# The last block's scan attention and adapters: one transpose a piece with tables added on DVE, the residual folded into a ScalarE scale, and unread products on TensorE in two places

## The edit

- The scan's pieces 0 and 1: instead of eight products of the rows with the identity and two of the tables, TensorE makes four transposes into one bank (both pieces together, in one place of its order), and VectorE adds each of the two tables from that bank into the exponents' tiles; ScalarE's exponentials then work in place. Pieces 2 and 3 are as before.
- The adapters' residual: the four products a group of the identity with the scaled rows are gone. ScalarE's scaled rows now carry the gate and the rows themselves (scale gate * rstd + 1, bias -gate * mean * rstd; one small VectorE operation more a group), and VectorE's last update adds them to the gated products.
- Routing: the logits are read in place, without a copy, and four hidden products become two of double width.
- `keep_warm(pe, bank, n)` issues n products of 128 x 256 whose result nobody reads: 3 and 4 in the experts' head, 14 behind the projection of group 0.

```diff
@@ -1414,7 +1414,9 @@
         shared_first(1, 0)
         pe.wait_ge(self.th_ready, 1)
         shared_first(2, 0)
+        m.keep_warm(pe, 1, 3)
         xt.tensor(pe, 1, lambda j: m.xn_all[:, G + j, :])
+        m.keep_warm(pe, 1, 4)
         pe.wait_ge(xt.lo_ready, xt.lo_at(2))
         shared_first(0, 1)
         shared_first(1, 1)
@@ -1803,30 +1805,39 @@
         for c in range(KC):
             act.activation(self.here(self.fade[:, c, :, :]), m.ident.unsqueeze(1).broadcast_to((P, G, P)), ACT.Exp, bias=self.bounds[:, c, 0:1], scale=0.0).then_inc(self.faded, 1)
 
-    def tensor_tables(self, pe, n, start):
+    def tensor_tables(self, pe, n):
         m = self.m
         pe.wait_ge(self.tables, 1)
         for kind, bank in enumerate(self.banks(n)):
-            mm = pe.matmul(bank[:, :], m.ident, self.table[:, kind, n % KC, :].unsqueeze(1).broadcast_to((P, G, P)), start=start, stop=not start, skip_group_check=True)
-            if not start:
-                mm.then_inc(self.raw, 1)
-
-    def tensor_exponents(self, pe, n, start):
+            pe.matmul(bank[:, :], m.ident, self.table[:, kind, n % KC, :].unsqueeze(1).broadcast_to((P, G, P)), start=True, stop=False, skip_group_check=True)
+
+    def tensor_exponents(self, pe, n):
         m = self.m
         g, c = divmod(n, KC)
         pe.wait_ge(m.rows[g], self.norm.rows_at(G))
-        if n == 1:
-            pe.wait_ge(self.exps, 2)
         for bank in self.banks(n):
             for j in range(G):
-                mm = pe.matmul(bank[:, j * P:(j + 1) * P], m.xn_all[:, G * g + j, c * P:(c + 1) * P], m.ident, start=start and j == 0, stop=not start and j == G - 1, skip_group_check=True)
-            if not start:
-                mm.then_inc(self.raw, 1)
+                mm = pe.matmul(bank[:, j * P:(j + 1) * P], m.xn_all[:, G * g + j, c * P:(c + 1) * P], m.ident, start=False, stop=j == G - 1, skip_group_check=True)
+            mm.then_inc(self.raw, 1)
+
+    def tensor_rows(self, pe, n):
+        m = self.m
+        pe.wait_ge(m.rows[0], self.norm.rows_at(G))
+        pe.wait_ge(self.edges, 3 + n)
+        for j in range(G):
+            mm = pe.transpose(self.banks(n)[n][:, j * P:(j + 1) * P], m.xn_all[:, j, n * P:(n + 1) * P], m.ident)
+        mm.then_inc(self.edges, 1)
+
+    def vector_exponents(self, dve, n):
+        dve.wait_ge(self.edges, 4 + n)
+        dve.wait_ge(self.tables, 1)
+        for kind, into in enumerate((self.here(self.z[n]), self.e[n])):
+            dve.tensor_tensor(into, in_blocks(self.banks(n)[n][:, :], G), self.table[:, kind, n, :].unsqueeze(1).broadcast_to((P, G, P)), ALU.add).then_inc(self.raw, 1)
 
     def scalar_exps(self, act, n):
         for kind, into in enumerate((self.here(self.z[n]), self.e[n])):
             act.wait_ge(self.raw, 2 * n + kind + 1)
-            act.activation(into, in_blocks(self.banks(n)[kind][:, :], G), ACT.Exp).then_inc(self.exps, 1)
+            act.activation(into, into if n < KC else in_blocks(self.banks(n)[kind][:, :], G), ACT.Exp).then_inc(self.exps, 1)
 
     def vector_q(self, dve, n):
         m = self.m
@@ -1913,8 +1924,8 @@
         self.xt = per_group([P, G, KC, P])
         assert m.used["f"] <= HEAD_ONLY
         m.used["f"] = L3F_ARENA
-        self.proj = per_group([P, G, ER + E])
-        self.logits = per_group([P, G, 2 * E])
+        self.proj = per_group([P, G, ER + 2 * E])
+        self.logits = [proj[:, :, ER:ER + 2 * E] for proj in self.proj]
         self.top = per_group([P, G, 8])
         self.chosen = per_group([P, G, 8])
         self.marked = per_group([P, G, 2 * E])
@@ -1929,6 +1940,8 @@
         self.hidden_t = per_group([P, G, P])
         self.centered, self.offsets = s("centered"), s("offsets")
         self.offset = [m.sb(f"l3f_offset{g}", [P, G]) for g in range(NG)]
+        self.gain = [m.sb(f"l3f_gain{g}", [P, G]) for g in range(NG)]
+        self.minus_gate = m.sb("l3f_minus_gate", [P, 1])
         self.loaded, self.raw, self.xt_ready, self.pads = s("loaded"), s("raw"), s("xt"), s("pads")
         self.projected, self.proj_ready, self.shifted_ready, self.exp_ready = s("projected"), s("proj"), s("shifted"), s("exp")
         self.hidden_ready, self.turned, self.turned_ready, self.out_ready = s("hidden"), s("turned"), s("turned_copy"), s("out")
@@ -1964,6 +1977,7 @@
         mm.then_inc(self.centered, 1)
 
     def vector_center(self, dve):
+        self.m.step(dve.tensor_scalar(self.minus_gate[:, :], self.gate, -1.0, None, ALU.mult))
         dve.wait_ge(self.centered, 1)
         for c in range(KC):
             dve.tensor_tensor(self.W[:, c, :], self.W[:, c, :], self.m.bank[0][:, 0:self.ER + self.E], ALU.subtract).then_inc(self.centered, 1)
@@ -1997,25 +2011,24 @@
         act.wait_ge(m.group_rstd_ready[g], self.norm.turn + 1)
         act.wait_ge(self.projected, G * g + 2 * q + 2)
         for j in (2 * q, 2 * q + 1):
-            act.activation(self.proj[g][:, j, :], self.proj_bank(g, j), ACT.Copy, scale=m.group_rstd[g][:, j:j + 1]).then_inc(self.proj_ready, 1)
+            act.activation(self.proj[g][:, j, 0:self.ER + self.E], self.proj_bank(g, j), ACT.Copy, scale=m.group_rstd[g][:, j:j + 1]).then_inc(self.proj_ready, 1)
 
     def vector_offset(self, dve, g):
         m = self.m
         dve.wait_ge(m.group_rstd_ready[g], self.norm.turn + 1)
-        dve.scalar_tensor_tensor(self.offset[g][:, :], m.group_mv[g][:, :, 0], -1.0, m.group_rstd[g][:, :], ALU.mult, ALU.mult).then_inc(self.offsets, 1)
+        dve.tensor_scalar(self.gain[g][:, :], m.group_rstd[g][:, :], self.gate, 1.0, ALU.mult, ALU.add).then_inc(self.offsets, 1)
+        dve.scalar_tensor_tensor(self.offset[g][:, :], m.group_mv[g][:, :, 0], self.minus_gate[:, 0:1], m.group_rstd[g][:, :], ALU.mult, ALU.mult).then_inc(self.offsets, 1)
 
     def scalar_scale(self, act, g):
         m = self.m
-        act.wait_ge(self.offsets, g + 1)
+        act.wait_ge(self.offsets, 2 * g + 2)
         for j in range(G):
-            act.activation(m.xn_all[:, G * g + j, :], m.X[:, G * g + j, :], ACT.Identity, bias=self.offset[g][:, j:j + 1], scale=m.group_rstd[g][:, j:j + 1]).then_inc(m.rows[g], 1)
+            act.activation(m.xn_all[:, G * g + j, :], m.X[:, G * g + j, :], ACT.Identity, bias=self.offset[g][:, j:j + 1], scale=self.gain[g][:, j:j + 1]).then_inc(m.rows[g], 1)
 
     def vector_choice(self, dve, g):
         m, E, K, ER = self.m, self.E, self.K, self.ER
         dve.wait_ge(self.proj_ready, G * g + G)
         dve.wait_ge(self.pads, 2 * NG)
-        m.step(dve.tensor_copy(self.logits[g][:, :, 0:E], self.proj[g][:, :, ER:ER + E]))
-        m.wait_steps(dve)
         for j in range(G):
             m.step(dve.max(self.top[g][:, j, :], self.logits[g][:, j, :]))
         m.wait_steps(dve)
@@ -2043,10 +2056,11 @@
         m.wait_steps(dve)
         m.step(dve.tensor_tensor(self.weight[g][:, :, :], self.kept[g][:, :, :], self.inv[g][:, :].unsqueeze(2).broadcast_to((P, G, E)), ALU.mult))
         m.wait_steps(dve)
-        for j in range(G):
-            spread = self.weight[g][:, j, :].unsqueeze(2).broadcast_to((P, E, R))
-            down = self.proj[g][:, j, 0:ER].rearrange("p (e r) -> p e r", e=E)
-            dve.tensor_tensor(self.hidden[g][:, j, :].rearrange("p (e r) -> p e r", e=E), down, spread, ALU.mult).then_inc(self.hidden_ready, 1)
+        for q in range(G // 2):
+            two = slice(2 * q, 2 * q + 2)
+            spread = self.weight[g][:, two, :].unsqueeze(3).broadcast_to((P, 2, E, R))
+            down = self.proj[g][:, two, 0:ER].rearrange("p j (e r) -> p j e r", e=E)
+            dve.tensor_tensor(self.hidden[g][:, two, :].rearrange("p j (e r) -> p j e r", e=E), down, spread, ALU.mult).then_inc(self.hidden_ready, 2)
 
     def tensor_hidden(self, pe, g):
         pe.wait_ge(self.xt_ready, 2 * NG)
@@ -2060,24 +2074,18 @@
             act.wait_ge(self.turned, G * g + j + 1)
             act.activation(self.hidden_t[g][:, j, :], self.turn_bank(j), ACT.Copy).then_inc(self.turned_ready, 1)
 
-    def tensor_residual(self, pe, g, free, count):
-        m = self.m
-        pe.wait_ge(free, count)
-        pe.wait_ge(m.rows[g], self.norm.rows_at(G))
-        for j in range(G):
-            pe.matmul(self.half(self.out_bank(g), j, D), m.ident, m.xn_all[:, G * g + j, :], start=j % 2 == 0, stop=False, skip_group_check=True)
-
     def tensor_out(self, pe, g):
         for j in range(G):
             pe.wait_ge(self.turned_ready, G * g + j + 1)
-            pe.matmul(self.half(self.out_bank(g), j, D), self.hidden_t[g][:, j, :], self.up[:, :], start=False, stop=True, skip_group_check=True).then_inc(self.out_ready, 1)
+            pe.matmul(self.half(self.out_bank(g), j, D), self.hidden_t[g][:, j, :], self.up[:, :], start=j % 2 == 0, stop=True, skip_group_check=True).then_inc(self.out_ready, 1)
 
     def update(self, dve, g):
         m = self.m
         for q in range(G // 2):
             two = slice(G * g + 2 * q, G * g + 2 * q + 2)
             dve.wait_ge(self.out_ready, G * g + 2 * q + 2)
```

(19 more changed lines are left out.)

## The computation

```python
def _wkv(w, u, k, v):                       # block 3 attention, k = layernorm(x), v = ctx
    def step(carry, kv_t):
        p, q, o = carry
        kt, vt = kv_t
        no = jnp.maximum(o, u + kt)
        A = jnp.exp(o - no)
        E = jnp.exp(u + kt - no)
        y = (A * p + E * vt) / (A * q + E)
        ...
def _L3_ffn_ref(x, router_w, experts_down, experts_up):   # E, R, K = 8, 16, 2
    logits = jnp.einsum('bsd,ed->bse', x, router_w)
    w, idx = jax.lax.top_k(logits, K)
    w = jax.nn.softmax(w, axis=-1)
    w_full = jnp.sum(jax.nn.one_hot(idx, E_) * w[..., None], axis=2)
    h = jnp.einsum('bsd,edr->bser', x, experts_down)
    return x + jnp.einsum('bser,bse,erd->bsd', h, w_full, experts_up)
...
x = x + tanh(g_ffn[1]) * _L1_ffn_ref(_layernorm(x), ...)      # shared and routed experts
x = x + tanh(g_ffn[2]) * _L2_ffn_ref(_layernorm(x), ...)      # gated feed-forward, 6 chunks
x = x + tanh(g_xattn[3]) * _L3_xattn_ref(8, 128, 256, w, u, _layernorm(x), ctx)
x = x + tanh(g_ffn[3]) * _L3_ffn_ref(_layernorm(x), router_w, experts_down, experts_up)
```

## Baseline

| | us |
|---|---|
| median of 3 runs (lowest, highest) | 461.93 (460.38, 465.78) |
| the profiled execution, its own time | 463.08 |
| span of the profiled execution | 461.3 |
| PE busy | 409.4 (89%) |
| PEld busy | 312.6 (68%) |
| DVE busy | 329.1 (71%) |
| ACT busy | 218.7 (47%) |
| POOL busy | 149.5 (32%) |

### Its profile

The page is one execution under the profiler, slowest core; times in us unless marked ns, Lnnn a source line. Parts: engine busy times, 40 slices in busy tenths (PEclk is TensorE's granted clock), DMA queues, the critical chain, the costliest instruction groups (busy, mean ns, idle before and its releaser), DMA issues.

```text
span 461.3 us, 7215 instructions
## 1 busy us (share of the span) xinstructions
PE 409.4 (89%) x2642; PEld 312.6 (68%) x2642; DVE 329.1 (71%) x696; ACT 218.7 (47%) x372; POOL 149.5 (32%) x147
## 2 busy tenths in 40 slices
PE   3999779989998969999999998998898898997685
PEld 1556567655554547877999987987786677784564
DVE  1745779977898975257677687667666486799985
ACT  1562113367776634345666646664643432331723
POOL 0161032655774011134444454665624000001000
PEclk9999999999999997999999999999998998999859
DMA  7920000031130100012333532324100000000002
GB/s 236 359 93 14 0 1 1 2 93 48 49 96 23 70 1 23 25 50 73 106 93 91 165 100 70 88 84 129 56 7 0 0 1 1 0 1 0 1 1 92
DMA packets 16099, 27.01 MB, mean 59 GB/s; under 512 B 2432, under 2 KB 7104, under 8 KB 16064
## 3 DMA queue, kind: packets, MB, share of 16 engines
q1 hardware_dynamic: 16064, 26.55, 18.8%
HBM read 25.43 MB, written 1.05 MB: 57 GB/s over the span
## 4 chain that ended last, share of the span: by engine, by line
PE 44%; DVE 33%; issue 8%; ACT 8%; DMA 3%; POOL 2%; SPq 1%; DVEq 0%; ACTq 0%; POOLq 0%
PE banks L1102 7%; PE banks L1104 6%; PE banks L1103 6%; DVE arena_f L1345 5%; PE banks L464 3%; PE banks L485 3%; PE banks L1027 3%; DVE arena_f L878 3%; PE banks L1681 3%; ACT arena_r L1292 2%; DVE xn_all L1090 2%; DVE stats L193 2%; DVE group_stats L1074 2%; DMA arena_r<-arena_r 1%; DVE arena_f L887 1%
## 5 line engine op out<-in xcount | busy, mean ns | idle before, releaser
L1222 POOL TENSOR_TENSOR arena_r<-arena_f,arena_r 128x512 fp32r<-128x512 f32 x47 | 63.6, 1353 | 95.4 <-ACT arena_r L1240 95.3
L1102 PE MATMUL banks<-xt_hi,arena_r 128*128 128x512 f32 x148 | 64.9, 439 | 6.2 <-DVE xt_lo L259 2.7
L1348 DVE TENSOR_TENSOR arena_r<-arena_f,arena_r 128x512 fp32r<-128x512 f32 x44 | 46.5, 1056 | 33.5 <-ACT arena_r L1292 33.5
L1102 PE MATMUL banks<-arena_r 128*128 128x256 f32 x200 | 57.4, 287 | 6.2 <-DVE arena_r L1348 5.3
L1104 PE MATMUL banks<-xt_hi,arena_r 128*128 128x512 f32 x148 | 60.1, 406 | 0.0
L1103 PE MATMUL banks<-xt_lo,arena_r 128*128 128x512 f32 x148 | 60.0, 406 | 0.0
L1104 PE MATMUL banks<-arena_r 128*128 128x256 f32 x200 | 56.5, 282 | 0.0
L1103 PE MATMUL banks<-arena_r 128*128 128x256 f32 x200 | 56.4, 282 | 0.0
L1345 DVE TENSOR_TENSOR arena_f<-arena_f 128x512 f32<-128x512 f32 x44 | 38.3, 870 | 16.7 <-ACT arena_f L1287 16.7
L1102 PEld LDWEIGHTS banks<-arena_r 128*128 128x128 f32 x200 | 38.0, 190 | 11.0 <-DVE arena_r L1348 8.3
L1292 ACT ACTIVATE arena_r<-arena_f 128x512 fp32r<-128x512 f32 x44 | 27.6, 626 | 37.1 <-DVE arena_f L1345 37.1
(11 more groups left out here) (254 smaller groups left out, 792.9 us busy)
## 6 DMA issues: line engine op xcount, KB each, us to landing
arena_f<-in_l1f_w SPq DMA_DIRECT2D x47, 256.0 KB, 2.6
arena_f<-in_l1a_k SPq DMA_DIRECT2D x8, 512.0 KB, 3.6
arena_f<-in_l2f_w SPq DMA_DIRECT2D x6, 384.0 KB, 3.3
CT<-in_ctx_t SPq DMA_DIRECT2D x2, 512.0 KB, 5.8
X<-in_x SPq DMA_DIRECT2D x2, 512.0 KB, 8.3
CN<-in_ctx SPq DMA_DIRECT2D x1, 1024.0 KB, 12.5
out_x<-X SPq DMA_DIRECT2D x4, 256.0 KB, 2.2
arena_f<-in_l0a_w SPq DMA_DIRECT2D x1, 768.0 KB, 9.4
```

What stands on the lines that cost most here:

```text
L1102: pe.matmul(out, ll, rh, start=start, stop=False, skip_group_check=True)
L1222: pool.tensor_tensor(self.w_lo[load % self.PARTS][:, :], self.w[load % self.WRING][:, :], f(self.w_hi[load % self.PARTS][:, :]), ALU.subtr ...
L1348: dve.tensor_tensor(self.quarter(self.h_lo, i), self.quarter(self.gated, i), f(self.quarter(self.h_hi, i)), ALU.subtract).then_inc(self.h_ ...
```

## Forecast, written ahead of the run

Three stretches were taken to decide, each with a different limit: experts' head, feed-forward with the scan's first group, adapters. With routing, the terms summed to 6.9 us, less 1 us for the clock: 456.0 us, between 453.5 and 459.5.

## Measured

Change in run time: -1.3%.

| | us |
|---|---|
| changed kernel, median of 4 runs (lowest, highest) | 457.38 (455.33, 458.23) |
| kernel before, median of 4 runs beside it | 462.65 (460.38, 465.78) |
| ratio, 95% interval | 0.9874 [0.9844, 0.9904] |
| profiled execution, its own time and its span | 457.6, 455.8 |

A forecast was written before the change was run, and what follows sets the result against it.

The forecast's parts named there:

- Head: Experts' head: seven unread products fill TensorE's gaps, so products taking 5.5 us at clock 0.50 take half; about 2.5 us gained.
- Scan beside the feed-forward: Feed-forward with the scan's first group: VectorE sets the pace instead of TensorE; only its 0.56 and 0.70 us waits gained, 1.3 us.
- Residual: Adapters: the 1.97 us residual products and most of ScalarE's idle 2.26 us leave the end; about 2 us gained.
- If the 14 unread products hold the clock: Adapters, at the end: if so, the projection of 3.25 us halves, with the gain capped at about 1.1 us.
- the prediction's cap: Adapters' projection: the reciprocal deviation, ready at 447.5 us, limits the gain from a faster projection to about 1.1 us.
- Routing: Routing: dropping the copy saves 0.2 us, the extra small operation costs 0.15 us.
- One us taken off for the clock in TensorE's new gaps: Feed-forward gaps (about 3 us before its last chunk) and thin work near the end may lower TensorE's clock; 1 us deducted.

## Review

### Why the prediction was right, and which of its terms were off

The prediction was 456.0 us (453.5 to 459.5), faster by over 1%; 457.38 us were measured, against 462.65 before. The main cause of the gain is what the change takes off TensorE where another engine waits for it: the scan's products beside the feed-forward (2.2 us) and the adapters' residual (1.7 us), each read from the stretch around it in the trace of a kernel with that work put back. The unread products in the experts' head add 1.3 us to their stretch. With those two pieces of work taken away and no unread product anywhere, the kernel took 457.69 us against 462.49 of the kernel before, beside it. That is 0.3 us more than the changed kernel's 457.38; a gain of 1.3 us is too small to show in these medians, and stands on the traces.

That the sum came so near is in part luck. It was 6.9 us less 1 us for the clock, 5.9 us, and 5.3 us were measured; the head was put 1.1 us too high, the scan 1.2 us too low, and the last projection gained about 0.6 us instead of 1.1.

- **Head, 2.5 us predicted, 1.3 to 1.4 measured.** The step was that unread products keep the clock, and that the waited-for products behind them then take half of 5.5 us. The mechanism was right: with the seven in place the twelve products behind them ran at a granted clock of 1.00 instead of 0.50; without them it fell to 0.5 again, for the first eight, and the stretch from group 1's transposes to the first routed product was 1.27 us longer. TensorE did get its 2.5 us: the eighteen shared products of group 1 held it from 172.27 to 179.47 us before and from 174.60 to 179.26 us after, 7.20 and 4.66 us. The term was mis-sized because it did not ask who would be next. After the first six of these products ScalarE's activations and copies of the shared experts, 0.69, 0.59, 1.06, 0.70 and 1.07 us in a row, now end last, and TensorE waits 2.08 us instead of 0.95 for the first routed product. The limit stood in the trace of before: ScalarE's same five ran from 175.23 us on with a single pause, of 0.18 us. So only the speed of the first six products counts: with fourteen of the eighteen slow, as before, the stretch took 11.92 us, and with eight slow 11.78. The Trainium skill, "TensorE: Matmul & The Clock Gate", section "What's actually happening", says that the throttled state is the default and that activity releases it; here the clock fell behind the gap after the transposes, and did not fall when unread work filled that gap, which agrees.
- **Scan beside the feed-forward, 1.3 us predicted, 2.5 measured.** The step was that TensorE sets the pace there before and VectorE after, so that only VectorE's later waits are gained. The change of pace was right: TensorE was busy for all of 388 to 410 us before, VectorE for 21.5 of these 22 us after. The term was mis-sized: it counted only the waits of 0.56 and 0.70 us before two chunks, and took the additions to fill the idle 2.95 us whole. The four additions take 2.48 us and not 2.8, and start as soon as the second chunk is done, so that VectorE's first product of the scan starts 3.77 us after that chunk's start instead of 4.38. That is 0.6 us more; the two chunks give 0.64 and 0.81, the ends of the stretch 0.2 each. With the products put back on TensorE alone, the stretch from the scan's rows to the feed-forward's update went from 28.43 to 30.62 us.
- **Residual, about 2 us predicted, 1.7 to 1.9 measured.** The step was that the adapters' four residual products of group 1 stand in the way of the last copies. With the residual back on TensorE, ScalarE's idle time before these copies was 2.25 us again, against 0.42, and the stretch from the scan's update of group 1 to the last update was 12.91 us long; kernels without it and with an equally fast projection took 11.17 and 11.06.
- **"If the 14 unread products hold the clock": they did not, and this step failed.** The products behind the projection of group 0 were to keep the clock for the projection of group 1, worth 1.1 us. The clock was at half again from 440.5 to 443.9 us, and that projection took 2.65 us, against 3.25 before. With the 14 removed it took 2.09, with all unread products removed 2.16, with the 14 kept and only the head's removed 3.77. So the 0.6 us by which this projection is shorter than before isn't owed to them: left alone, TensorE got its clock back in time too. What each trace gets here hangs on where its clock fell, and one profile of a kernel can't tell that from chance. Nor was there more to win than the prediction's cap, which held: with the residual put back and the projection at 2.09 us, that last stretch was 12.91 us against 13.97 before, 1.06 us less, some 0.1 of it from the routing. With 20 such products and the clock at 1.00 throughout it was 11.06 us, against 11.17 with none, because GpSimd's reciprocal deviation releases ScalarE.
- **Routing, 0.2 us saved and 0.15 us lost predicted.** The copy's 0.21 us are gone from ScalarE's last projection row to VectorE's first routing operation (0.24 us before, 0.03 after). The extra small operation cost nothing: it ran at 444.94 us, ahead of an idle time of 0.89 us on VectorE.
- **One us taken off for the clock in TensorE's new gaps.** The gap ahead of the last chunk is there, 2.68 us. In three of the altered kernels, those without the head's unread products, without the 14 and without any, the clock fell behind it between 415 and 421 us, and the stretches around it stayed at 28.40 and 23.6 us: VectorE sets the pace there. That part of the deduction was needless.
- **What the sum left out.** The places of the change gave 6.5 us in the traces (1.41, 2.48, 0.17 and 2.44); the spans differ by 5.5. The rest lies elsewhere: 2.3 us lost before the experts' head, at two falls of the clock near 62 and 100 us, and 1.3 gained between the head and the scan, where the kernel before lost its clock at 352 us. No instruction of the change sets the time there.

### What to carry to other kernels

When a slow stretch of one engine is to be shortened, read in the timeline how long the next engine in the chain works without a pause, and cap the gain by that: here products that became 2.5 us shorter gave 1.3 to 1.4. In this kernel unread products were worth 1.3 us where products that ScalarE waited for followed idle stretches of TensorE, and nothing where another engine ended last. Move work to an engine with idle time only up to that idle time, and then expect that engine to be the limit for all that follows.

### What the runs showed that was not expected

- The clock's falls lie in different places from one profile to the next. In the eight profiles the same projection of group 1 took 2.09 us three times, and 2.16, 2.65, 2.85, 3.25 and 3.77 once each; single executions of the kernel with 20 unread products at the end spread from 455.8 to 460.8 us. The Trainium skill, in the section named above, says that the count of slow products at the start of one and the same kernel varies from run to run. What was measured here of one and the same kernel is its mean granted clock, 0.981 to 0.992 in these executions, which agrees.
- All seven profiles of the changed kernel and its variants have the clock at half for 3 us or more near 60 us of the span, and five of them also near 100 us, where the one profile of the kernel before has 1.00. In the changed kernel's profile the two places cost 2.3 us. No instruction that the change touches comes that early. Whether this is a chance of one profile or something systematic wasn't tried; if it were systematic, the change would lose there part of what it gains elsewhere.
- A clock at half while TensorE is idle, or while nobody waits for it, cost nothing: without the unread products at the end the clock was at half for some 10 us, the scan's last transposes took 1.97 us instead of 1.09 under VectorE's routing, and the stretch, 11.17 us, was among the shortest.
